# Output fields split into 32-dimension halves, whose products VectorE and GpSimd add ahead of the sums over dimensions

## The diff under test

The number of steps stays 390 (195 a half). In 180 of a half's steps the tile now holds 32 dimensions of four pairs (a "quad") instead of 64 dimensions of two: one step makes the products of the lower 32 dimensions (`low`), the next those of the upper (`high`). An addition then puts two quads' `high` onto their `low` (128x2048 each); of the 90 additions VectorE has 54 and GpSimd 36, the latter placed between its gathers. One ones-matmul a tile of the added products gives four sums, so a half has 210 of them in place of 390. The other 15 steps (the block beside an odd one, and pairs inside a block) stay as they were. ScalarE copies each block into quads as well (four copies of 32 rows). To fit, the embeddings are kept in rings, the gather ring has 7 slots in place of 8, and the two large weights of the dense layers are loaded late, into buffers then free.

```diff
-K_RING, RAW_RING, Y_RING, PRODS, DIAG_RING = 4, 8, 8, 3, 2
-BATCHED = 4
-LAG = 3
+K_RING, RAW_RING, EMB_RING, QUAD_RING, DIAG_RING, PRODS = 4, 7, 6, 11, 2, 3
+LOW_RING, HIGH_RING, PLAIN_RING = 12, 6, 4
+UNITS_A_BATCH = 4
 LEAD = 2
-
+QUADS = BLOCKS // 2 - 1
+SLOT_ROWS = 4
+ROUNDS_A_GROUP = 32 // SLOT_ROWS
+GATHER_AHEAD = 3
+SUM_LAG = 9
+POOL_OF_TEN = 4
...
-    steps, tiles = [], []
+
+    steps, units = [], []
     for n in range(BLOCKS):
-        for m in range(n):
-            steps.append(("full", n, m))
-            for f in range(2):
-                tiles.append([(2 * m, 2 * n + f), (2 * m + 1, 2 * n + f)])
+        for m in range(n // 2):
+            units.append(("quad", n, m, len(steps) + 1))
+            steps += [("quad", n, m, half, len(units) - 1) for half in range(2)]
+        if n % 2:
+            units.append(("pairs", n, n - 1, len(steps)))
+            steps.append(("pairs", n, n - 1, 0, len(units) - 1))
         if n % 4 == 3:
-            steps.append(("diag", n, n))
-            tiles.append([(2 * b + 1, 2 * b) for b in (n - 3, n - 2)])
-            tiles.append([(2 * b, 2 * b + 1) for b in (n - 1, n)])
-    return steps, tiles
-
-
-STEPS, TILES = plan()
-NSTEPS, NTILES = len(STEPS), len(TILES)
+            units.append(("diag", n, n, len(steps)))
+            steps.append(("diag", n, n, 0, len(units) - 1))
+    return steps, units
+
+
+STEPS, UNITS = plan()
+NSTEPS, NUNITS = len(STEPS), len(UNITS)
 CHUNKS = NSTEPS // CHUNK
-GROUPS = -(-NTILES // GROUP)
-assert NSTEPS % CHUNK == 0
-
-BATCHES = [list(range(s, min(s + BATCHED, NSTEPS))) for s in range(0, NSTEPS, BATCHED)]
+ROUNDS = -(-NUNITS // 2)
+GROUPS = -(-ROUNDS // ROUNDS_A_GROUP)
+BATCHES = [list(range(u, min(u + UNITS_A_BATCH, NUNITS))) for u in range(0, NUNITS, UNITS_A_BATCH)]
 NBATCH = len(BATCHES)
-FIRST = [next((s for s, x in enumerate(STEPS) if x[1] == n), 0) for n in range(BLOCKS)]
-
-
-def z_row(q):
-    return q // GROUP, 32 * (q % 4) + 2 * ((q % GROUP) // 4)
+FIRST = [next((s for s, x in enumerate(STEPS) if x[1] >= n), 0) for n in range(BLOCKS)]
+LAST = [max((s for s, x in enumerate(STEPS) if x[1] <= n), default=0) for n in range(BLOCKS)]
...
+PAIRS = HALVES * NQUADS // 2
...
+def pairs_of(u):
+
+    kind, n, m, _ = UNITS[u]
+    if kind == "quad":
+        return [[(4 * m + g, 2 * n + f) for g in range(4)] for f in range(2)]
+    if kind == "pairs":
+        return [[(2 * m, 2 * n + f), (2 * m + 1, 2 * n + f)] for f in range(2)]
+    return [[(2 * b + 1, 2 * b) for b in (n - 3, n - 2)], [(2 * b, 2 * b + 1) for b in (n - 1, n)]]
...
+def pair_ends(p):
+
+    h, i = divmod(2 * p + 1, NQUADS)
+    return h * NSTEPS + UNITS[QUAD_UNIT[i]][3]
+
+
+def batch_due(B):
+
+    h, j = divmod(B, NBATCH)
+    return h * NSTEPS + max(UNITS[u][3] + (SUM_LAG if UNITS[u][0] == "quad" else 3) for u in BATCHES[j])
+
+
+def batch_of(h, u):
+    return h * NBATCH + u // UNITS_A_BATCH
+
+
+def by_pool(p):
+
+    return (p + 1) * POOL_OF_TEN // 10 > p * POOL_OF_TEN // 10
+
+
+def before(p):
+
+    return sum(by_pool(i) == by_pool(p) for i in range(p + 1))
...
+        def wait_added(eng, p):
+            eng.wait_ge(pool_added if by_pool(p) else dve_added, before(p))
...
+            sp.wait_ge(block_turned, HALVES * BLOCKS)
+            sp.dma_start(w1_sb, w1).then_inc(w1_in, 16)
+
+            sp.wait_ge(y_ready, (HALVES - 1) * NSTEPS + DIAG_STEP[-2] + 1)
+            sp.dma_start(w2_sb, w2).then_inc(w1_in, 16)
...
         def _(pool):
+            def gather(b, t, f):
+                h, n = divmod(b, BLOCKS)
+                slot, field = b % RAW_RING, 2 * n + f
+                if (t, f) == (0, 0) and b >= RAW_RING:
+                    pool.wait_ge(block_turned, b - RAW_RING + 1)
+                pool.indirect_dma_start(
+                    raw[:, slot, t, EMBED * f:EMBED * (f + 1)], None, tables[field],
+                    bass.IndirectOffsetOnAxis(ap=idx[:, TPH * h + t, field:field + 1], axis=0),
+                ).then_inc(gathered[slot], 16)
+
+            def add(p):
+                if by_pool(p):
+                    pool.wait_ge(y_ready, pair_ends(p) + 1)
+                    i, k = 2 * p % LOW_RING, 2 * p % HIGH_RING
+                    pool.tensor_tensor(low[:, i:i + 2, :], low[:, i:i + 2, :], high[:, k:k + 2, :],
+                                       ALU.add).then_inc(pool_added, 1)
             pool.wait_ge(idx_in, 16)
+            adds = 0
             for b in range(HALVES * BLOCKS):
-                h, n = divmod(b, BLOCKS)
-                slot = b % RAW_RING
-                if b >= RAW_RING:
-                    pool.wait_ge(block_turned, b - RAW_RING + 1)
-                for t in range(TPH):
-                    for f in range(2):
-                        field = 2 * n + f
-                        pool.indirect_dma_start(
-                            raw[:, slot, t, EMBED * f:EMBED * (f + 1)], None, tables[field],
-                            bass.IndirectOffsetOnAxis(ap=idx[:, TPH * h + t, field:field + 1], axis=0),
-                        ).then_inc(gathered[slot], 16)
+
+                due = 0
+                if b >= GATHER_AHEAD:
+                    h, n = divmod(b - GATHER_AHEAD, BLOCKS)
+                    while adds + due < PAIRS and pair_ends(adds + due) <= h * NSTEPS + LAST[n]:
+                        due += 1
+                for i in range(2 * TPH):
+                    gather(b, i // 2, i % 2)
+                    for k in range(due * i // (2 * TPH), due * (i + 1) // (2 * TPH)):
+                        add(adds + k)
+                adds += due
+            for p in range(adds, PAIRS):
+                add(p)
...
                 if b:
-                    pe.wait_ge(emb_ready, b)
+                    pe.wait_ge(turned_free, b)
                 for t in range(TPH):
                     last = pe.transpose(turned[:, P * t:P * (t + 1)], raw[:, slot, t, :], ident)
                 last.then_inc(block_turned, 1)
...
-                if kind == "full":
-                    for f in range(2):
-                        rows = slice(EMBED * f, EMBED * (f + 1))
-                        last = pe.matmul(acc[:, f, :], w[rows, :], emb[rows, h, n, :], start=True, stop=True,
-                                         tile_position=(EMBED * f, 0))
-                else:
+                if kind == "diag":
                     for f in range(2):
                         rows = slice(EMBED * f, EMBED * (f + 1))
                         for r in range(2):
                             cols = slice(EMBED * r, EMBED * (r + 1))
-                            last = pe.matmul(acc[cols, f, :], w[rows, cols], emb[rows, h, n - 3 + 2 * f + r, :],
+                            b = h * BLOCKS + n - 3 + 2 * f + r
+                            last = pe.matmul(acc[cols, f, :], w[rows, cols], emb[rows, b % EMB_RING, :],
                                              start=True, stop=True, tile_position=(EMBED * f, EMBED * r))
+                else:
+                    b = h * BLOCKS + n
+                    for f in range(2):
+                        rows = slice(EMBED * f, EMBED * (f + 1))
+                        last = pe.matmul(acc[:, f, :], w[rows, :], emb[rows, b % EMB_RING, :],
+                                         start=True, stop=True, tile_position=(EMBED * f, 0))
                 last.then_inc(prod_ready, 1)
...
             def sum_batch(B):
                 h, j = divmod(B, NBATCH)
-                steps = BATCHES[j]
-                first = 2 * steps[0]
-                g = first // GROUP
-                if first % GROUP == 0 and h * GROUPS + g:
+                units = BATCHES[j]
+                g = units[0] // 2 // ROUNDS_A_GROUP
+                if units[0] // 2 % ROUNDS_A_GROUP == 0 and h * GROUPS + g:
                     pe.wait_ge(z_saved, h * GROUPS + g)
-                pe.wait_ge(y_ready, h * NSTEPS + steps[-1] + 1)
-                for s in steps:
-                    S = h * NSTEPS + s
+                for u in units:
+                    if UNITS[u][0] == "quad":
+                        wait_added(pe, (h * NQUADS + NUMBER[u]) // 2)
+                    else:
+                        pe.wait_ge(y_ready, h * NSTEPS + UNITS[u][3] + 1)
+                for u in units:
                     for f in range(2):
-                        q = 2 * s + f
-                        c, slot = 32 * (q % 4), (q % GROUP) // 4
-                        last = pe.matmul(zsum[c:c + 32, :], sel[:, SEL - 2 * slot:SEL - 2 * slot + 32],
-                                         y[:, S % Y_RING, f, :], start=(slot == 0),
-                                         stop=(q + 4 >= min(NTILES, GROUP * (g + 1))), tile_position=(0, c))
+                        _, c, row = z_place(u, f)
+                        if UNITS[u][0] == "quad":
+                            ys = low[:, (h * NQUADS + NUMBER[u]) % LOW_RING, HALF * f:HALF * (f + 1)]
+                            ones = sel4
+                        else:
```

(185 more changed lines are left out.)

3 lines of the change are left out of this document (removed).

## The program it belongs to

```python
e = jnp.stack([tbl_0[ids[:, 0]], ..., tbl_39[ids[:, 39]]], axis=1)   # 1024 x 40 x 64
p = e[:, row]        # row, col: the 780 pairs i < j
q = e[:, col]
z = jnp.einsum('bpk,epk,bpe->bp', p, kernel, q)
h = jnp.concatenate([z, dense_ctx], axis=1)
h = jnp.maximum(h @ W_top1 + b_top1, 0.0)   # 796 -> 512
h = jnp.maximum(h @ W_top2 + b_top2, 0.0)   # 512 -> 256
y = h @ W_top3                              # 256 -> 1
```

## Where the time went without the edit

| | us |
|---|---|
| median of 3 runs | 700.35 |
| lowest, highest | 699.03, 700.5 |
| the profiled execution | 699.07 |
| its span | 697.3 |
| TensorE matmuls busy | 642.2 (92%) |
| VectorE busy | 452.5 (65%) |
| GpSimd busy | 303.1 (43%) |
| ScalarE busy | 64.5 (9%) |

### Profiler output for the unedited kernel

The page is one execution under the profiler, slowest core; times in us unless marked ns, Lnnn a source line. Parts: engine busy times, 40 slices in busy tenths (PEclk is TensorE's granted clock), DMA queues, the critical chain, the costliest instruction groups (busy, mean ns, idle before and its releaser), DMA issues.

```text
span 697.3 us, 8716 instructions
## 1 busy us (share of the span) xinstructions
PE 642.2 (92%) x3472; PEld 226.3 (32%) x3472; DVE 452.5 (65%) x390; ACT 64.5 (9%) x109; POOL 303.1 (43%) x324
## 2 busy tenths in 40 slices
PE   0157999999999999999999999999999999999997
PEld 0022333333333333333333333333333333334342
DVE  0033678787888788878678788788888888860000
ACT  0111101110000010000310100100000001001111
POOL 6777777777777761430677777700000000000000
PEclk9998999999999999999999999999999999999999
DMA  7112222222222231212122232211111111000000
GB/s 248 26 28 62 64 67 65 77 71 64 82 67 83 65 82 46 72 50 61 44 70 75 65 83 65 67 57 39 57 38 58 39 58 39 20 1 0 0 1 0
DMA packets 23466, 39.33 MB, mean 56 GB/s; under 512 B 7905, under 2 KB 8033, under 8 KB 23298
## 3 DMA queue, kind: packets, MB, share of 16 engines
q1 hardware_dynamic: 13186, 28.26, 12.9%
q0 software_dynamic: 10240, 10.51, 6.9%
HBM read 38.73 MB, written 0.00 MB: 56 GB/s over the span
## 4 chain that ended last, share of the span: by engine, by line
PE 86%; POOL 9%; issue 3%; ACT 1%; DMA 1%; DVE 0%
PE prod L201 48%; PE zsum L225 25%; PE prod L255 10%; POOL raw L169 9%; PE turned L184 3%; PE prod L208 1%; ACT h L309 0%; DMA idx<-ids 0%; DMA raw<-tbl,idx 0%; DVE y L331 0%; ACT emb L283 0%; ACT diag L281 0%; ACT y L313 0%
## 5 line engine op out<-in xcount | busy, mean ns | idle before, releaser
L331 DVE TENSOR_TENSOR y<-prod,emb 128x1024 f32<-128x1024 f32 x380 | 441.4, 1218 | 163.2 <-PE prod L201 161.9
L169 POOL DMA_INDIRECT raw<-tbl,idx x320 | 302.9, 946 | 150.0 <-issue 95.5
L201 PE MATMUL prod<-emb,kw 64*128 64x512 f32 x1520 | 364.4, 612 | 0.0
L201 PEld LDWEIGHTS prod<-emb,kw 64*128 64x128 f32 x1520 | 137.0, 187 | 208.4 <-issue 115.4
L225 PE MATMUL zsum<-y,cst 128*32 128x512 f32 x1560 | 190.6, 604 | 1.4 <-DVE y L331 1.4
L225 PEld LDWEIGHTS zsum<-y,cst 128*32 128x32 f32 x1560 | 41.8, 110 | 131.7 <-issue 83.9
L184 PE MATMUL turned<-cst,raw 128*128 128x128 f32 x160 | 28.0, 301 | 48.3 <-DMA raw<-tbl,idx 46.6
L281 ACT COPY diag<-turned 64x512 f32<-64x512 f32 x40 | 23.2, 580 | 429.8 <-PE turned L184 429.8
L255 PE MATMUL prod<-z,w_sb 128*128 128x512 f32 x112 | 48.6, 594 | 0.0
L184 PEld LDWEIGHTS turned<-cst,raw 128*128 128x128 f32 x160 | 17.9, 148 | 77.7 <-issue 42.2
L255 PEld LDWEIGHTS prod<-z,w_sb 128*128 128x128 f32 x112 | 21.1, 190 | 27.5 <-issue 27.5
(11 more groups left out here) (3 smaller groups left out, 0.3 us busy)
## 6 DMA issues: line engine op xcount, KB each, us to landing
kw<-kstream SPq DMA_DIRECT2D x78, 320.0 KB
raw<-tbl,idx POOLq DMA_INDIRECT x320
w_sb<-w SPq DMA_DIRECT2D x1, 1792.0 KB
w_sb<-w SPq DMA_DIRECT2D x1, 512.0 KB
idx<-ids SPq DMA_DIRECT2D x1, 160.0 KB, 2.6
cst<-consts SPq DMA_DIRECT2D x1, 95.0 KB, 2.9
z<-dense_t SPq DMA_DIRECT2D x1, 64.0 KB
w_sb<-w SPq DMA_DIRECT2D x1, 1.0 KB
```

The costliest lines, as they stand in the source:

```text
L169: pool.indirect_dma_start(raw[:, slot, t, EMBED * f:EMBED * (f + 1)], None, tables[field], bass.IndirectOffsetOnAxis(ap=idx[:, TPH * h + t ...
L201: last = pe.matmul(acc[:, f, :], w[rows, :], emb[rows, h, n, :], start=True, stop=True, tile_position=(EMBED * f, 0))
L331: dve.tensor_tensor(y[:, S % Y_RING, :, :], prod[S % PRODS][:, :, :], e, ALU.mult).then_inc(y_ready, 1)
```

## Timing with the edit

Run time went up by 17.3%.

| | before | after |
|---|---|---|
| median, us | 699.69 | 821.16 (820.22 to 821.45, 4 runs) |
| span of the profiled execution, us | 697.3 | 819.7 |
| ratio | | 1.1733, 95% interval 1.1713 to 1.1754 |

The kernel became 17% slower, outside the predicted range. The page after: the engines' busy time, the chain of waits, and the groups that answer to the earlier trace rows.

What follows compares the result with a forecast made beforehand. VectorE was to replace TensorE as the bottleneck: 90 us start, 427 us of steps and 117 us of additions, ending near 634 us; plus 74 us tail, 24 us at the middle and 5 us waits: 737 us, range 708 to 762.

Steps and rivals of the forecast that it cites:

- VectorE's pace: From 90 us on: 368 steps cost 427 us and 51 additions 117 us; with a 74 us tail, 708 us.
- the order on GpSimd: At the batch's middle, additions inside the gather order delay the second half's fourth block of gathers, costing about 24 us.
- the length of GpSimd's additions: TensorE and VectorE waiting for GpSimd's 36 additions, at least 2.3 us each, may add some 5 us.
- The sums on TensorE shrink and it stops setting the pace: Sum matmul records fall from 1560 to 840; TensorE's main part loses about 88 us, to roughly 1.2 us a step.
- An addition costs VectorE 2.3 us: VectorE's 54 additions of 128x2048, estimated at 2.3 us each: 0.34 us a step, making 1.5 us a step.
- ScalarE's copies: ScalarE's added small copies were said to stay hidden; no time was given for them.

## Review

### Why the prediction named the right direction and the wrong size

The main cause: the additions cost 171 us, more than three times the 48 us that the halved sums give back. With all 90 additions left out the kernel takes 650.4 us, where the kernel before takes 698.8; with them 821.2. Of the 171 us, GpSimd's 36 additions are worth 75.6 (745.6 us without them) and VectorE's 54 a further 95.1; taken out in the other order they are 80.8 and 89.9.

The prediction was 737 us, with a range of 708 to 762. The 84 us that it missed divide by its own terms: 37.6 us for VectorE's pace, 6.6 for the order on GpSimd, and 40.0 for the length of GpSimd's additions.

- *The sums on TensorE shrink and it stops setting the pace.* Right in kind, with less gained than forecast. With no additions at all TensorE ends last again and is busy for 582.5 us in place of 642.2: 60 us less, where the prediction had 88; its products took 18 us more (382.3 against 364.4 us). With the additions TensorE waits.
- *An addition costs VectorE 2.3 us.* Right: the estimate came from a product half as long (1218 ns), and 2.29 us were measured where GpSimd adds nothing. In the changed kernel the mean is 2.55 us, as eight of the 54, begun during an addition of GpSimd, took 2.97 to 5.79 us.
- *VectorE works without gaps from 90 us on, which gives 708 us.* Wrong, and one of the two large misses. With GpSimd's additions out, the case that this sum describes, the kernel took 745.6 us. VectorE's busy time from 90 us on was 536.3 us (forecast: 544), but 41.7 us of gaps came on top. Almost half of them (19.0 us) lie around the middle of the batch, where blocks follow closely. There a block's transposes wait for ScalarE's copies of the block before, up to six and 4.8 us a block, which the prediction called hidden. In the dense part an in-order TensorE with three PSUM buffers was seen to stand still around an addition and then to put its sums between VectorE and the next products. How the gaps divide among these is read from the timeline only; no run separates them.
- *The order on GpSimd costs 24 us at the middle of the batch.* Right there: with GpSimd's additions kept in place but cut to 222 ns, the 22 steps behind the first half took 23 us more than without them. The whole kernel took 776.2 us, 30.6 more, because the same order costs time in the first third too, which the prediction left out.
- *GpSimd's additions cost only some 5 us of waits.* Wrong, the largest miss. Their length is worth 45.0 us (776.2 to 821.2). The prediction said at least 2.3 us each, 83 us for the 36, and took nearly all of it for hidden without a reason; measured are 4.53 us each, 163 us, in a queue where a block's gathers already take 10 us. While blocks have few steps, that queue is what ends last: from 390 to 540 us its gathers are 66% of the chain of waits and its additions 18%. The prediction took the stretch in which gathers limit the pace from the kernel before (to 90 us), and did not ask how much longer it becomes once the same queue also adds; it lasted to about 230 us, and came back at 375. The Trainium skill (GPSIMD Engine Reference, section 3.1) gives 4497 ns for such an addition on GpSimd; this case's 4534 ns agrees. The prediction quoted that figure, but its 5 us follow neither from it nor from the 2.3 us.
- *Not in the prediction at all: the two engines hold each other up.* All 36 gathers whose issue began during an addition of VectorE ended only 0.81 to 0.85 us after it, 2.0 to 2.84 us in place of 0.95, which raised the time of all 320 from 302.9 to 362.3 us; an addition of VectorE that met one of GpSimd's ended 2.15 to 2.17 us after it. With VectorE's additions replaced by equally long work with one input in PSUM, issued one multiplication earlier, the kernel took 788.6 us, 32.5 less, and the gathers were back at 945 ns. These 32.5 us are no further item: they are part of the 171. The Trainium skill (SBUF — State Buffer, section "Who interferes with whom": "A DVE instruction with two SBUF inputs contends with a GpSimd instruction that reads SBUF") bears on it. The trace agrees for GpSimd's addition, beside which VectorE's waited while GpSimd's own kept 4.50 to 4.57 us, and shows the same for the issue of its indirect gathers, whose offsets lie in SBUF.

A rival theory, that the whole cost is VectorE's, fell: without VectorE's additions the kernel still took 731.3 us, 80.8 above the kernel with none. Its opposite, that all is GpSimd's, fell as well: without GpSimd's it took 745.6 us, 95.1 above. And giving VectorE all 90 took 802.6 us: GpSimd's share of the work was no help, though it looks idle for most of the span before. What stays open is the share of TensorE's lower clock: while it waits its granted clock falls (0.83 from 375 to 540 us), and its product matmuls averaged 666 ns against 626 with no additions. That follows from the waits, but it may lengthen them, and no run separates it; it is inside the 171 us.

### What to carry to other kernels

Work moved to an engine with idle time is judged by that engine's queue in the stretch where it is last, not by its share of the span: GpSimd was busy for 43% before, yet it was already what the start waited for, and here its queue feeds everything else. An operation put between others in an in-order queue is charged for its length, for what it waits for, and for what stands behind it; here the length cost 45.0 us and the other two together 30.6. When the bottleneck moves to another engine, its busy time is a lower bound: leave room for gaps (here 42 us on 536), since few buffers, in-order neighbours and copies that were hidden before may now cost it time.

### What the runs showed of the hardware that was not expected

- VectorE's addition with both inputs in SBUF held up the issue of GpSimd's indirect gathers until it was over: 36 of 36 that began during one took 2.0 to 2.84 us against 0.95, mean 1132 ns against 946 over 320. A multiplication as long that reads PSUM and one buffer in SBUF held up none of the 60 that began during it: mean 945 ns.
- GpSimd's float32 addition of 128x2048 took 4.53 us, VectorE's 2.29; GpSimd's of 128x16 took 0.22. VectorE's, begun during GpSimd's, took up to 5.79 us and ended 2.16 us after it.
- As TensorE began to wait, its granted clock fell: 0.83 from 375 to 540 us, where the kernel before had 1.00 from 150 us to the end of its steps. Of its two levels, 1.2 and 2.4 GHz, it thus spent part of the stretch at the lower. From 99 to 104 us, around the end of a wait of 10.17 us, the granted clock was 0.50, the lower level, and a pair of sum matmul records took 1.07 us against 0.62 at 115.83. TensorE was waiting for others there, so this followed from the loss; whether it added to it was not tried.
